# A 3x3 convolution on group-normalised images: both images of a pair in one matmul, rows stored without gaps

## The chip, the cores and the metric

The kernel runs on one core of one Trainium2 chip. The metric is the device time of one execution in microseconds (us). Times of single instructions and waits come from one profiled execution.

## The reference

The input x has 32 images of 192 channels and 56 x 56 points, in fp32. The kernel returns x plus a 3x3 convolution of the group-normalised x (32 groups of 6 channels), with bias:

```python
def _gn(v, G=32, eps=1e-5):
    B_, C_, H_, W_ = v.shape
    g = v.reshape(B_, G, C_ // G, H_, W_)
    m = jnp.mean(g, axis=(2, 3, 4), keepdims=True)
    s = jnp.var(g, axis=(2, 3, 4), keepdims=True)
    return ((g - m) / jnp.sqrt(s + eps)).reshape(v.shape)
# padding 1, stride 1, 192 channels out; weight is (192, 192 * 3 * 3)
x = x + _L0_conv_ref(_gn(x), L0_conv_weight, L0_conv_bias)
```

## The kernel before

**Tiling.** The images go in 16 pairs. A pair is held as three units on 128 partitions: A and B are the first 128 channels of the two images, R is the other 64 channels of both, one image on each half of the partitions. The 56 rows are cut into four steps (`TILES` = 4, 3, 4, 3 tile rows), and a tile row gives 4 output rows (`OUT`). The convolution is a Winograd transform along the height, F(4,3): from 6 input rows come 6 planes (`POINTS`), each plane is convolved along the width by three shifted matmuls, and 4 output rows are combined from the six products. Sixteen-bit accuracy is stretched by splitting planes and weights into a high and a low fp16 part.

**One step k on each engine.**
- VectorE makes the planes of step k+1, unit by unit in the order R, A, B: `differences` (L625), `quads` (L636), `transform` (L648 to L656) into the one buffer `v`. ScalarE then scales `v` to the high fp16 part (`high`, L479), and VectorE writes the low part (`low`, L664). The buffer `v` is used for the next unit when `low` has read it.
- SyncE copies unit R's planes into the stacked operand `st` of each image (`stack`), loads x and stores results. The rows of the next pair are loaded in two parts, early and late (L237 and L242).
- TensorE works in three stages of two chains (one chain is one of the six planes). In each stage it takes the units A, B, R in turn. A chain is 14 matmuls (`terms`). For A and B the stationary operand has 128 output channels; for R each image has 64, and the two matmuls of a pair write the two halves of the partitions. The moving operand is n rows of 56 out of rows of 58 (`WP`) that lie 6 rows apart. Each unit has two PSUM banks of its own. TensorE waits for `low` of A and the stack of image 0 before unit A, and for `low` of B and the stack of image 1 before unit B.
- ScalarE copies each unit's sums out of PSUM after each stage (`copy_stage`, L491). The sums go on accumulating over the stages, so TensorE's next stage of a unit waits for that unit's copy. A copy of stage 0 waits for the `halve` of the step before, one of the later stages for the `rows` of the step before (`rowed`). Between the copies, in a fixed order, stand `high` of the three units and the statistics of the next pair: sums over x (L410) and squares (L426), in steps 0 to 2, and in step 2 the group means (`centre`) and spreads (`deviation`). For the group sums TensorE multiplies with small 0/1 matrices (`average`, L332), once before unit B of stage 0 and once at the start of stage 2 of step 2. GpSimd prepares their operands.
- VectorE also combines the products: `halve` (L672) after stage 1, and in the next step `rows` (L687 to L690) and `add_x` (L698) for each unit. In step 2 it also inverts the deviations (`inverse`, four small operations).

The order on VectorE is written out by hand. In the body of step k it is: `transform` R; `rows` A, `rows` B, `add_x` A; `differences` A, `low` R, `quads` A, `transform` A; `add_x` B, `rows` R; `differences` B, `low` A, `quads` B, `transform` B; `add_x` R, `halve` A, `low` B, `halve` B, `halve` R; `differences` and `quads` R of the step after. Here planes belong to step k+1, `rows` and `add_x` to step k-1, `halve` to step k. ScalarE's order is: `high` R; copies of stage 0 with `high` A behind them; copies of stage 1 with `high` B behind them; copies of stage 2.

## Time and profile before

| | |
|---|---|
| median of 3 runs | 1513.2 us (1512.68 to 1513.95) |
| profiled execution | 1511.88 us, span 1510.1 us |
| TensorE matmuls busy | 1448.2 us, 96% of the span |
| TensorE weight loads busy | 1369.0 us, 91% |
| VectorE busy | 1373.5 us, 91% |
| ScalarE busy | 915.5 us, 61% |
| granted TensorE clock, mean | 0.998 of full speed |

The span runs from the first to the last instruction of the profiled execution. Busy time counts an engine as busy when at least one of its instructions is under way. Times in the rows are microseconds from the span's start unless they are marked ns.

### The profile page before, as it was taken

What the parts mean: (1) busy time and instruction counts of PE and PEld (TensorE: products, weight loads), DVE (VectorE), ACT (ScalarE), POOL (GpSimd) and SP (SyncE); (2) the same over time, 40 slices, a digit from 0 to 9 for tenths busy, and PEclk for the clock granted to TensorE, in tenths of its full rate; (3) what the DMA queues carried; (4) which work ended last, traced back from release to release, by engine and by line L of the source; (5) the groups of instructions that cost most, each with busy time, mean ns of one, the idle gap of its engine ahead of it and who ended that gap; (6) DMA issues with size and microseconds to landing.
All of it is one profiled execution on the core that took longest, in us unless ns stands there. A gap on an engine that the chain in (4) does not pass through costs nothing.

```text
span 1510.1 us, 50141 instructions
## 1 busy us (share of the span) xinstructions
PE 1448.2 (96%) x21648; PEld 1369.0 (91%) x21648; DVE 1373.5 (91%) x2804; ACT 915.5 (61%) x1538; POOL 91.2 (6%) x133
## 2 busy tenths in 40 slices
PE   1499999999999999999999999999999999999998
PEld 0399999999999999999999999999999999999997
DVE  7988989989898998989999898998989899898994
ACT  6275573846648475673947658485674947558332
POOL 1010010101001010010101001010000101001000
PEclk9999999999999999999999999999999999999999
DMA  6454738557385654738556374754728456474542
GB/s 183 125 146 120 224 106 231 133 160 204 78 239 132 187 153 129 228 89 239 144 162 183 93 229 127 206 147 133 229 71 259 132 163 173 116 217 117 132 111 87
DMA packets 85086, 239.31 MB, mean 158 GB/s; under 512 B 14720, under 2 KB 14848, under 8 KB 78720
## 3 DMA queue, kind: packets, MB, share of 16 engines
q1 hardware_dynamic: 84864, 236.10, 56.3%
q8 instruction: 169, 2.77, 0.8%
q14 instruction: 53, 0.43, 0.1%
HBM read 79.17 MB, written 77.07 MB: 103 GB/s over the span
## 4 chain that ended last, share of the span: by engine, by line
PE 83%; DVE 9%; ACT 3%; DMA 2%; issue 1%; SPq 1%; POOL 0%; ACTq 0%; DVEq 0%; POOLq 0%
PE ps L361 83%; DMA out<-xt 1%; DVE va L664 1%; DVE diff L625 1%; DVE xt L698 1%; ACT unread L426 1%; DVE v L651 1%; DVE vr L664 1%; DMA xt<-w_cols 1%; ACT va L479 0%; DVE v L654 0%; DVE rest L672 0%; DMA xt<-x 0%; DVE v L648 0%; ACT unread L410 0%
## 5 line engine op out<-in xcount | busy, mean ns | idle before, releaser
L361 PE MATMUL ps<-va,ua 128*128 128x224 f16 (+3 forms) x13824 | 1093.9, 249 | 19.9 <-DVE va L664 15.7
L361 PEld LDWEIGHTS ps<-va,ua 128*128 128x128 f16 (+1 forms) x13824 | 881.1, 102 | 89.3 <-issue 36.4
L491 ACT ACTIVATE prod<-ps,unscale 128x448 f32<-128x448 f32 (+1 forms) x576 | 325.5, 581 | 369.1 <-PE ps L361 365.2
L361 PE MATMUL ps<-st,ur 128*128 128x224 f16 (+3 forms) x4608 | 487.6, 248 | 0.0
L361 PEld LDWEIGHTS ps<-st,ur 128*128 128x128 f16 (+1 forms) x4608 | 312.8, 102 | 2.8
L361 PE MATMUL ps<-st,us 128*128 128x224 f16 (+3 forms) x1536 | 286.3, 247 | 0.0
L361 PE MATMUL ps<-st,ul 128*128 128x224 f16 (+3 forms) x1536 | 285.8, 247 | 0.0
L664 DVE SCALAR_TENSOR_TENSOR va<-v,rstd,va 128x1008 f16<-128x1008 f32 (+1 forms) x128 | 184.8, 1444 | 95.4 <-ACT va L479 95.2
L479 ACT ACTIVATE va<-v,rstd 128x1008 f16<-128x1008 f32 (+1 forms) x128 | 163.0, 1274 | 112.7 <-DVE v L656 112.6
L698 DVE SCALAR_TENSOR_TENSOR xt<-part,biases,xt 128x896 f32<-128x896 f32 (+1 forms) x192 | 197.4, 1028 | 0.1
L625 DVE TENSOR_TENSOR diff<-xt 128x896 f32<-128x896 f32 (+1 forms) x192 | 185.7, 967 | 0.2
L410 ACT ACTIVATE unread<-xt 128x3136 bf16<-128x3136 f32 x48 | 135.1, 2815 | 19.8 <-DMA xt<-x 19.5
L426 ACT ACTIVATE unread<-xt,neg_mean 128x3136 bf16<-128x3136 f32 x48 | 139.1, 2898 | 0.1
L479 ACT ACTIVATE vr<-v,rstd 128x1344 f16<-128x1344 f32 x64 | 81.7, 1276 | 78.3 <-DVE v L656 76.1
L651 DVE SCALAR_TENSOR_TENSOR v<-diff 128x168 f32<-128x168 f32 (+1 forms) x384 | 120.5, 355 | 0.0
L361 PEld LDWEIGHTS ps<-st,ul 128*128 128x128 f16 (+1 forms) x1536 | 116.2, 102 | 2.4
L672 DVE SCALAR_TENSOR_TENSOR rest<-prod 128x448 f32<-128x448 f32 (+1 forms) x192 | 102.4, 560 | 17.5 <-ACT prod L491 17.5
L361 PEld LDWEIGHTS ps<-st,us 128*128 128x128 f16 (+1 forms) x1536 | 116.4, 102 | 0.9
L648 DVE SCALAR_TENSOR_TENSOR v<-diff 128x448 f32<-128x448 f32 (+1 forms) x192 | 107.5, 560 | 0.0
L636 DVE SCALAR_TENSOR_TENSOR quad<-xt 128x448 f32<-128x448 f32 (+1 forms) x192 | 107.4, 560 | 0.0
L664 DVE SCALAR_TENSOR_TENSOR vr<-v,rstd,vr 128x1344 f16<-128x1344 f32 x64 | 92.2, 1440 | 3.7 <-ACT vr L479 3.7
L654 DVE SCALAR_TENSOR_TENSOR v<-quad,mean 128x224 f32<-128x224 f32 (+1 forms) x192 | 79.8, 416 | 0.0
(74 smaller groups left out, 638.1 us busy)
## 6 DMA issues: line engine op xcount, KB each, us to landing
xt<-x SPq DMA_DIRECT2D x32, 1232.0 KB, 8.9
st<-vr SPq DMA_DIRECT2D x192, 174.0 KB, 3.3
out<-xt SPq DMA_DIRECT2D x64, 448.0 KB, 4.9
st<-vr SPq DMA_DIRECT2D x192, 130.5 KB, 3.5
out<-xt SPq DMA_DIRECT2D x64, 336.0 KB, 4.3
xt<-x SPq DMA_DIRECT2D x32, 616.0 KB, 12.5
out<-xt SPq DMA_DIRECT2D x64, 224.0 KB, 3.0
st<-vr SPq DMA_DIRECT2D x64, 173.9 KB, 3.9
```

Source lines behind the costliest of these rows:

```text
L361: mm = nc.tensor.matmul(ps[at, CHAINS * t + chain, 0:n * W], lhs, tile_of(i, which, kx), start=(stage == 0 and i_term == 0), stop=(i_term ...
L410: nc.scalar.activation(unread[:], x_flat(par, t), ACT.Copy, accum_out=total[:, t:t + 1])\
L426: nc.scalar.activation(unread[:], x_flat(par, t), ACT.Square, bias=neg_mean[:, t:t + 1], accum_out=squares[:, t:t + 1]).then_inc(summed, 1)
L479: nc.scalar.mul(to[:, :, :, 1:1 + W].rearrange("p t s c -> p (t s) c"), v[:, 0:n].rearrange("p t s c -> p (t s) c"), rstd[:, par, t:t + 1])\
L491: nc.scalar.mul(prod[:, t, stage, :, 0:n], ps[:, CHAINS * t:CHAINS * (t + 1), 0:n], unscale[:, c:c + 1])\
L625: nc.vector.tensor_tensor(diff[:, 0:n].rearrange("p t i c -> p (t i c)"), g[:, 2:OUT * n + 2].rearrange("p h c -> p (h c)"), g[:, 0:OUT * ...
L636: nc.vector.scalar_tensor_tensor(quad[:, 0:n].rearrange("p t i c -> p t (i c)"), d12, -4.0, d34, ALU.mult, ALU.add).then_inc(quaded, 1)
L648: nc.vector.scalar_tensor_tensor(v[:, 0:n, 4:6].rearrange("p t i c -> p t (i c)"), d01, -4.0, d23, ALU.mult, ALU.add)
L651: nc.vector.scalar_tensor_tensor(v[:, 0:n, SLOT[i]], diff[:, 0:n, 1], 2.0, diff[:, 0:n, 2], ALU.mult, sign)
L664: nc.vector.scalar_tensor_tensor(view(1), v[:, 0:n].rearrange("p t s c -> p (t s) c"), rstd[:, par, t:t + 1], view(0), ALU.mult, ALU.subtr ...
L672: nc.vector.scalar_tensor_tensor(rest[:, t, :, 0:n], prod[:, t, 0, :, 0:n], 2.0, prod[:, t, 1, :, 0:n], ALU.mult, ALU.subtract).then_inc(h ...
L698: nc.vector.scalar_tensor_tensor(y, part[:, t % 2, 0:n].rearrange("p t i c -> p (t i c)"), biases[:, t // 2:t // 2 + 1], y, ALU.add, ALU.add)\
```

## The change

Rows lie 57 elements apart instead of 58, and in the order slot by slot: all tile rows of one plane stand together, so that the end of one row is the left border of the next. A matmul then reads one run of n x 57 - 1 elements (227 or 170) instead of n runs of 56. The junk column between rows is computed and left out when the sums are copied.

The units A and B are computed together. One matmul takes the rows of both images as two runs (454 or 340 columns) and has 64 output channels; two of them, one for each half of the partitions, replace one matmul of 128 channels for A and one for B. So a stage has the slots `AB_X` and `AB_Y` (the two chains, a PSUM bank each) and R (two banks). In the first step of all, stage 0 of `AB_X` is done one image after the other. The paired products are kept side by side, and `halve`, `rows` and `add_x` have two units, PAIRED (A and B) and SINGLE (R).

The buffers `diff`, `v` and the planes are laid out accordingly, and `part` is now one buffer for all units. The second `average` stands ahead of stage 2's `AB_X`, the first one between `AB_X` and `AB_Y` of stage 0.

```diff
-WP = W + 2
+WP = W + 1
...
-        va = sb("va", [P, 2, 2, 2, MAXT, POINTS, WP], F16)
+        va = sb("va", [P, 2, 2, 2, CELLS], F16)
...
+            def paired(stage, chain, j, images, start):
                 n, kp = TILES[j], j % 2
-                images = (t,) if t != R else (0, 1)
-                couts = slice(0, P) if t != R else slice(P, CH)
+                to = lambda side: ps[side * REST:(side + 1) * REST, chain, 0:2 * n * WP]\
+                    .rearrange("p (i c) -> p i c", i=2)[:, images, 0:n * WP - 1]
+                for i, (lhs, rows_) in enumerate(terms(
+                        stage, chain,
+                        lambda s, part, kx: va[:, kp, images, part, s * n * WP + kx:(s + 1) * n * WP + kx - 1],
+                        lambda s, which, kx: st[:, kp, images, which, s * n * WP + kx:(s + 1) * n * WP + kx - 1])):
+                    for side in (0, 1):
+                        mm = nc.tensor.matmul(to(side), lhs[:, side * REST:(side + 1) * REST], rows_,
...
-                        for t in (A, B, R):
-                            if stage == 0 and t != R:
-                                pe.wait_ge(low_ready[t], k + 1)
-                                pe.wait_ge(stacked[j % 2][t], STACK_INC * (2 * n + j // 2 + 1))
-                            if (j, stage, t) == (2, 0, B) and not last:
-                                average(n + 1, 0)
-                            if (j, stage, t) == (2, 2, A) and not last:
-                                average(n + 1, 1)
-                            if k == 0 and t == A:
-                                pe.wait_ge(weights_ready, stage + 1)
-                            pe.wait_ge(copied[t], STAGES * k + stage + 1)
-                            stage_of_products(stage, t, j)
+                        if stage == 0:
+                            pe.wait_ge(low_ready[A], k + 1)
+                            pe.wait_ge(stacked[j % 2][0], STACK_INC * (2 * n + j // 2 + 1))
+                            if k:
+                                pe.wait_ge(low_ready[B], k + 1)
+                                pe.wait_ge(stacked[j % 2][1], STACK_INC * (2 * n + j // 2 + 1))
+                        if k == 0:
+                            pe.wait_ge(weights_ready, stage + 1)
+                        if (j, stage) == (2, 2) and not last:
+                            average(n + 1, 1)
+                        pe.wait_ge(copied[AB_X], STAGES * k + stage + 1)
...
+                            paired(stage, AB_X, j, slice(0, 2), stage == 0).then_inc(products, 1)
+                        if (j, stage) == (2, 0) and not last:
+                            average(n + 1, 0)
+                        pe.wait_ge(copied[AB_Y], STAGES * k + stage + 1)
+                        paired(stage, AB_Y, j, slice(0, 2), stage == 0).then_inc(products, 1)
+                        pe.wait_ge(copied[R], STAGES * k + stage + 1)
+                        single(stage, j).then_inc(products, 1)
...
-            def copy_stage(stage, k, t, j):
+            def copy_stage(stage, k, slot, j):
...
                 if stage == 0:
-                    act.wait_ge(halved, 3 * k + t + 1)
+                    act.wait_ge(halved, 2 * k + slot // 2 + 1)
                 else:
-                    act.wait_ge(rowed[t], k + 1)
+                    act.wait_ge(rowed[slot // 2], k + 1)
...
                         if behind:
-                            rows(k - 1, A, before[1])
-                            rows(k - 1, B, before[1])
-                            add_x(k - 1, A, *before)
+                            rows(k - 1, PAIRED, before[1])
                         if ahead:
                             differences(k + 1, A, *following)
                             low(k + 1, R, *following)
                             quads(k + 1, A, *following)
                             transform(k + 1, A, *following)
                         if behind:
-                            add_x(k - 1, B, *before)
-                            rows(k - 1, R, before[1])
+                            add_x(k - 1, PAIRED, *before)
                         if ahead:
                             differences(k + 1, B, *following)
                             low(k + 1, A, *following)
                             quads(k + 1, B, *following)
                             transform(k + 1, B, *following)
                         if behind:
-                            add_x(k - 1, R, *before)
-                        halve(k, A, j)
+                            rows(k - 1, SINGLE, before[1])
+                            add_x(k - 1, SINGLE, *before)
                         if ahead:
                             low(k + 1, B, *following)
-                        halve(k, B, j)
-                        halve(k, R, j)
+                        halve(k, PAIRED, j)
+                        halve(k, SINGLE, j)
```

`single` issues unit R's matmuls as before, each of one run. SyncE's stores of A and B both wait for the finished PAIRED unit, and ScalarE's order of copies is the old one with the slots X and Y in the places of A and B.

## Rows read from the trace of the kernel before

**Rows 1.** The page: the busy line of the engines, and the chain that ended last.
```profile
PE 1448.2 (96%) x21648; PEld 1369.0 (91%) x21648; DVE 1373.5 (91%) x2804; ACT 915.5 (61%) x1538; POOL 91.2 (6%) x133
PE 83%; DVE 9%; ACT 3%; DMA 2%; issue 1%; SPq 1%; POOL 0%; ACTq 0%; DVEq 0%; POOLq 0%
```
**Rows 2.** Who waited for whom: us in total, times, longest us.
```profile
DVE va L664 <- ACT va L479: 95.2, 50, 4.6
```
**Rows 3.** Timeline of TensorE: start us, us, operation, count, [idle before].
```profile
422.87 1.07 PE L361 MATMUL ps<-va,ua 128*128 128x224 f16 x9
...
439.91 1.06 PE L361 MATMUL ps<-va,ua 128*128 128x224 f16 x9
...
448.45 0.84 PE L361 MATMUL ps<-va,ua 128*128 128x168 f16 x9
...
452.70 0.86 PE L361 MATMUL ps<-va,ua 128*64 128x168 f16 x18
...
453.77 0.83 PE L361 MATMUL ps<-va,ua 128*64 128x168 f16 x18
...
467.80 1.07 PE L361 MATMUL ps<-va,ua 128*128 128x224 f16 x9
...
485.05 1.05 PE L361 MATMUL ps<-va,ua 128*128 128x224 f16 x9
...
493.58 0.84 PE L361 MATMUL ps<-va,ua 128*128 128x168 f16 x9
...
512.93 1.07 PE L361 MATMUL ps<-va,ua 128*128 128x224 f16 x9
```
**Rows 4.** Timeline of VectorE in the same period.
```profile
441.71 1.27 DVE L664 SCALAR_TENSOR_TENSOR va<-v,rstd,va 128x1008 f16<-128x1008 f32 x1 [1.63 <-ACT va L479]
442.89 1.16 DVE L672 SCALAR_TENSOR_TENSOR rest<-prod 128x448 f32<-128x448 f32 x2
...
449.72 1.14 DVE L698 SCALAR_TENSOR_TENSOR xt<-part,biases,xt 128x896 f32<-128x896 f32 x1
...
452.06 1.62 DVE L664 SCALAR_TENSOR_TENSOR vr<-v,rstd,vr 128x1344 f16<-128x1344 f32 x1 [0.19 <-ACT vr L479]
...
457.60 0.39 DVE L689 SCALAR_TENSOR_TENSOR part<-rest,prod 128x224 f32<-128x224 f32 x1
457.90 0.39 DVE L690 SCALAR_TENSOR_TENSOR part<-prod,rest 128x224 f32<-128x224 f32 x1
...
464.65 1.62 DVE L664 SCALAR_TENSOR_TENSOR va<-v,rstd,va 128x1344 f16<-128x1344 f32 x1
...
488.10 1.27 DVE L664 SCALAR_TENSOR_TENSOR va<-v,rstd,va 128x1008 f16<-128x1008 f32 x1 [3.70 <-ACT va L479]
...
511.44 1.62 DVE L664 SCALAR_TENSOR_TENSOR va<-v,rstd,va 128x1344 f16<-128x1344 f32 x1
```
**Rows 5.** Timeline of ScalarE, `high` of unit R twice in that period.
```profile
450.61 1.41 ACT L479 ACTIVATE vr<-v,rstd 128x1344 f16<-128x1344 f32 x1
...
469.87 1.14 ACT L479 ACTIVATE vr<-v,rstd 128x1008 f16<-128x1008 f32 x1 [1.07 <-DVE v L656]
```
**Rows 6.** Timeline of the late load of x and the sum over it.
```profile
443.61 1.50 SPq L237 DMA_DIRECT2D xt<-x  x2
...
447.05 2.82 ACT L410 ACTIVATE unread<-xt 128x3136 bf16<-128x3136 f32 x1 [0.75 <-DMA xt<-x]
```
**Rows 7.** Timeline of a later period, ScalarE and TensorE.
```profile
740.90 1.14 ACT L479 ACTIVATE vr<-v,rstd 128x1008 f16<-128x1008 f32 x1 [1.07 <-DVE v L656]
...
755.59 0.25 PE L332 MATMUL ps<-pieces,mats 128*128 128x6 bf16 x4 [0.42 <-POOLq L581]
```
**Rows 8.** Timeline of TensorE in the first step.
```profile
59.54 1.07 PE L361 MATMUL ps<-va,ua 128*128 128x224 f16 x9 [2.24 <-DVE va L664]
...
69.50 1.84 PE L361 MATMUL ps<-va,ua 128*128 128x224 f16 x9 [4.12 <-ACT prod L491]
```
**Rows 9.** Groups by form: busy us, mean ns of one | idle before.
```profile
L361 PEld LDWEIGHTS ps<-va,ua 128*64 128x64 f16 x6912 | 297.9, 108 | 31.4 <-issue 18.0
```

More of the change, by code:

```diff
@@ new lines, in terms @@
+            def terms(stage, chain, parts, stacks):
+                s = CHAINS * stage + chain
+                for kx in range(KX):
+                    yield ua[:, 0, s, kx], parts(s, 0, kx)
+                    yield ua[:, 1, s, kx], parts(s, 0, kx)
+                    yield ua[:, 0, s, kx], parts(s, 1, kx)
+                for kx in range(KX):
+                    yield ur[:, s, kx], stacks(s, 0, kx)
+                yield ul[:, s], stacks(s, 0, KX - 1)
+                yield us[:, s], stacks(s, 1, 0)
@@ new lines, in paired @@
+            def paired(stage, chain, j, images, start):
+                n, kp = TILES[j], j % 2
+                to = lambda side: ps[side * REST:(side + 1) * REST, chain, 0:2 * n * WP]\
[6 more added lines that the diff above has]
+                        mm = nc.tensor.matmul(to(side), lhs[:, side * REST:(side + 1) * REST], rows_,
+                                              start=(start and i == 0), stop=(i == TERMS - 1),
+                                              skip_group_check=not (start and stage == 0 and images.start == 0))
+                return mm
@@ new lines, in single @@
+            def single(stage, j):
+                n, kp = TILES[j], j % 2
+                for chain in range(CHAINS):
+                    sides = [terms(stage, chain,
+                                   lambda s, part, kx, i=i: va[:, kp, i, part,
+                                                               s * n * WP + kx:(s + 1) * n * WP + kx - 1],
+                                   lambda s, which, kx, i=i: st[:, kp, i, which,
+                                                                s * n * WP + kx:(s + 1) * n * WP + kx - 1])
+                             for i in (0, 1)]
+                    for i_term, both in enumerate(zip(*sides)):
+                        for i, (lhs, rows_) in enumerate(both):
+                            mm = nc.tensor.matmul(ps[i * REST:(i + 1) * REST, R_BANK + chain, 0:n * WP - 1],
+                                                  lhs[:, P:CH], rows_,
+                                                  start=(stage == 0 and i_term == 0), stop=(i_term == TERMS - 1),
+                                                  skip_group_check=stage > 0)
+                return mm
@@ new lines, in finals, with halve @@
+            def finals(unit, j):
+                return (prod, rest, 2 * TILES[j]) if unit == PAIRED else (prod_r, rest_r, TILES[j])
+            def halve(k, unit, j):
+                held, half, tiles = finals(unit, j)
+                dve.wait_ge(copied[(AB_Y, R)[unit]], STAGES * k + 3)
+                nc.vector.scalar_tensor_tensor(half[:, :, 0:tiles * W], held[:, 0, :, 0:tiles * W], 2.0,
+                                               held[:, 1, :, 0:tiles * W], ALU.mult, ALU.subtract).then_inc(halved, 1)
@@ new lines, in rows @@
+            def rows(k, unit, j):
+                held, half, tiles = finals(unit, j)
+                dve.wait_ge(copied[(AB_Y, R)[unit]], STAGES * k + 4)
+                dve.wait_ge(halved, 2 * k + unit + 3)
+                if unit == SINGLE:
+                    dve.wait_ge(finished[PAIRED], k + 1)
+                at = lambda src: src[:, 0:tiles * W].rearrange("p (t c) -> p t c", c=W)
+                plus1, minus2 = (at(held[:, 1, c]) for c in (0, 1))
+                plus0, minus5 = (at(held[:, 2, c]) for c in (0, 1))
+                minus1, plus2 = (at(half[:, c]) for c in (0, 1))
+                to = part[:, 0:tiles]
@@ L712, in _ @@
                 dve.sem_inc(copied[t], 1)
-                dve.sem_inc(rowed[t], 1)
-            dve.sem_inc(halved, 3)
+            for unit in (PAIRED, SINGLE):
+                dve.sem_inc(rowed[unit], 1)
+            dve.sem_inc(halved, 2)
             for c in (0, 1):
@@ L853, in _ @@
                 body(m, first=m == 0, last=m == PAIRS // 2 - 1)
-            for t in (A, B, R):
-                rows(STEPS * PAIRS - 1, t, STEPS - 1)
-                add_x(STEPS * PAIRS - 1, t, 1, STEPS - 1)
+            for unit in (PAIRED, SINGLE):
+                rows(STEPS * PAIRS - 1, unit, STEPS - 1)
+                add_x(STEPS * PAIRS - 1, unit, 1, STEPS - 1)
 def kernel(x, L0_conv_weight, L0_conv_bias):
```

174 lines of the change are left out of this document (78 added, 96 removed).

## The prediction

> **What bounds the kernel now.** I read the page first: TensorE is busy 96% of the span, VectorE 91%, and the chain that ended last is TensorE's matmuls for 83% [rows 1]. So TensorE sets the end, but VectorE is close behind, and the table of waits says where VectorE's slack is: most of it in front of one operation, `low` (L664) waiting for ScalarE's `high` (L479), 95.2 us in 50 waits [rows 2]. Then I read one period in order of time. A period is one pair of images, four steps j0 to j3 with 4, 3, 4, 3 tile rows; I count from the start of j0 at 422.87. TensorE starts the steps at 0, 25.58, 44.93, 70.71 and the next period at 90.06 [rows 3]; it never stops. That is 8.52 us a stage of four tile rows and 6.45 of three.
>
> Beside it runs a loop that VectorE and ScalarE close. Call "low B" the last planes that a step needs. Low B for j1 ends at 20.11, for j2 at 43.40, for j3 at 66.50, for the next j0 at 90.19 (start plus duration) [rows 4]. The first and third are released by TensorE: stage 2 of the step starts at 17.04, then ScalarE copies unit R, writes `high` B, VectorE writes low B, done 3.07 us later; in j2 the statistics (`deviation`) stand between, 4.32 us after the stage's start at 62.18 [rows 3, 4]. VectorE waits there 1.63 and 3.70 us. The second and fourth come from pure VectorE work: 23.29 us after the one before (0.19 of it a wait, so 23.10) and 23.69 (0.6 of it the four `inverse` steps). These two light and two heavy stretches alternate because VectorE makes the next step's planes while TensorE does this one: the heavy one falls beside TensorE's short step (19.35 us). Low B for j0 is done at 90.19, after the step has started; nothing stalls since unit B starts a third of a stage (2.85 us) into the step. That third is what the change touches.
>
> **The matmuls.** Before, a stage is 84 array slots of 224 (168) moving columns; the 28 slots of unit R are pairs of 64-channel matmuls. After, it is 28 pairs of 454 (340) columns and 28 of 227 (170): 19,068 columns for 18,816, 1.3% more. At 2.4 GHz 18,816 columns are 7.84 us; the stage takes 8.52. A chain of 14 column-half pairs of 168 takes 1.07 us, 76 ns for 70 ns of columns [rows 3], so pairs do run side by side, and the rest is about 1.5 ns for each row of 56, and some 0.2 us a stage for changing form. If the excess goes with the gaps, a pair of 454 in two runs costs 189.2+3, one of 227 94.6+1.5: 28 x 288.3 = 8.1 us, and likewise 6.1 for three tile rows. Bounds: 7.95 and 5.95 with no excess; 8.45 and 6.3 if it stays as a share of columns. I take 8.1 and 6.1, as two gapless runs replace eight gapped rows. TensorE alone would then need 6 x 14.2 + 0.4 = 85.6 us a period instead of 90.06 (the 0.4 are the two averages, which stay 128 wide and now break the form).
>
> A rule speaks against the halves. The Trainium skill, TensorEngine Tiling (Array Packing), Restrictions, says column tiling switches off the fast weight load; by TensorE: Matmul & The Clock Gate, LDWEIGHTS, 64 columns would then take 53 ns, 107 for a pair one behind the other, an estimate from that page by which a pair of three tile rows could not pass faster. Unit R's pairs of 168 columns do pass at 76 ns with both loads [rows 3]: the trace disagrees.
>
> **The waits that move.** Four edits, each read from the code and priced by [rows 4].
> 1. Both images are in one matmul, so low B is due at the step's start, 2.85 us sooner. Cost: the cover of that loop.
> 2. VectorE's finals get larger and fewer. 448 elements pass in 0.54 us, 224 in 0.30, 896 with a bias in 1.07 (next start minus start, and the pair of `rest` at 442.89); so 0.07 fixed and 1.04 ns an element. Right behind low B two halves of 448 (1.07) become one of 896 and one of 448 (1.55): +0.47. Eight row operations of 224 become four of 448: -0.27. Two `add_x` of 896 become one of 1792: -0.13. `halve` A (0.51) moves behind low B. New patterns have runs of 56, as many old ones had; I price them at the same rate.
> 3. `rows` of R, which ended at 458.29, in the middle of VectorE's stretch, now stand after `transform` of B, near its end. But ScalarE's copy of R's stage 1 waits for exactly that (`rowed`), and behind it in ScalarE's queue stands `high` B, on which low B waits. So in a heavy stretch: `rows` of R end, copy about 0.45, `high` B 1.42, low B 1.62. Before, `add_x` R (1.07), `halve` A (0.51) and low B (1.62) ended the stretch.
>    Sum: 23.10 - 1.07 - 0.51 - 1.62 = 19.90; +0.47 - 0.27 - 0.13 = 19.97; + 0.1 + 0.45 + 1.45 + 1.65 = 23.6 us. The stretch gets 0.5 longer, though VectorE has 0.47 less to do.
> 4. Low R of step j2 comes sooner on VectorE, since `add_x` A no longer stands before it: about 8.0 us after low B instead of 8.9. Its `high` ended at 29.15 [rows 5], held up by a sum over x on ScalarE that started at 24.18 when the late rows of x had landed, whose load was issued at 20.74 after a wait for a store [rows 6]. That transfer does not become faster with TensorE. VectorE would come at 27.3 and wait 1.9 us; if the queue runs 0.5 ahead, 1.4. Bounds: 0 and 2.0. I take 1.5.
>
> **First half of a period.** Stage 2 of j0 starts at 16.2, low B at 19.3, plus 23.6, plus the wait of 1.5, plus 0.1 to start TensorE: j2 starts at 44.5. TensorE alone would be there at 42.6.
>
> **Second half.** Now low B ends just before the step does instead of 1.5 us before. ScalarE's `high` R of the next step starts 3.60 us after low B's end in the trace (466.27 to 469.87) [rows 4, 5]; two larger halves make it 3.95, 3.85 after j2's start instead of 2.07. Behind it ScalarE works without a pause through squares, means and spreads, and the second average on TensorE waits for them. A later period shows the link: `high` at 740.90, average at 755.59 with TensorE held 0.42 [rows 7], 14.69 later. So the average comes at 18.5, where TensorE would be ready at 16.3: a stall of 2.2 us a period. Stage 2 starts at about 18.7, low B ends at 22.7 (the statistics follow the average; 22.6 to 23.0), then 0.6 + 23.6 + 0.1: the next period starts 47.0 after j2, where the trace has 45.13.
>
> Period: 44.5 + 47.0 = 91.5, against 90.06: +1.4. Fifteen periods carry statistics and x loads: +21. The last has neither and is bound by 42.9 and then TensorE, 85.6 for 89.7: -4. The first step gains about +1 (image B alone in half form), the tail +1 (larger finals behind the last copies). Sum +19. The profiled execution took 1511.9 us for a span of 1510.1, the median of the runs shown is 1513.2; from the middle of the two I forecast 1531.
>
> **Rivals.**
> A. *TensorE's saving shows* (12%). If my stretches are too long, for instance because stalls let VectorE and ScalarE catch up more than I see, the period is TensorE's 85.6, or 88.9 with the upper matmul costs: 16 x -4.5 gives 1442, 16 x -1.2 about 1495. For: 83% of the chain [rows 1]. Against: low B ended 1.5 us ahead of j2 and after j0's start. It decides once a heavy stretch with its waits is under about 22 us.
> B. *x is no longer awaited* (16%): the load lands 1.5 us earlier, the period is 90.0, and the sum 1511, 1505 with a little less elsewhere. For: the wait was only 0.75 us here. Against: the load hangs on stores and early loads, whose bytes are the same.
> C. *The clock falls in the new stalls* (11%). In the first step a wait of 2.24 us left nine matmuls at 1.07 us, one of 4.12 made them 1.84 [rows 8], the lower level of 1.2 GHz. The new stalls are 2.2 at the average and 1.9 at each of the two starts. A fall in j2 would be hidden by the later wait; one at j0 delays low B: 0.8 us for nine matmuls, about 1.5 in all if the next go likewise. 15 x 1.5 gives 1553. The Trainium skill, TensorE: Matmul & The Clock Gate, HAM oscillation, has idle gaps throttle the array; the trace agrees for the longer gap alone.
> D. *The weight loads bind* (3%). A load of 64 columns lasts 108 ns [rows 9], more than the 72 of a pair of 170 columns. Were nothing of it to overlap, each short step would take 42 x 2 x 36 ns = 3 us more, of which 1.9 are cover: +1.1 twice a period, 1564. The rule of the page weighed above points the same way. Against: the pairs of unit R.
> E. *The loop binds as worked out* (58%): 1531, own range 1519 to 1545 (the wait 0.9 to 2.0, restarts of TensorE 0 to 0.2 a stall).
>
> The range 1504 to 1554 leaves out A, D and about a third of C, some 19%. Within 0.2% (3 us) is what a measurement here cannot tell from none. Faster: A 12, B 7, E 1: 20%. Same: B 5, E 1: 6%. Slower: 74%.
>
> **What would show it.** Right: TensorE's stage at 8.1 and 6.1 us where it runs; waits of TensorE for L664's successor (`low`), at the starts of j0 and j2, and for the pieces at the average, 2 us each period; VectorE with fewer microseconds busy yet waits for ScalarE before low B in every step, not every second; ScalarE's copy of R waiting for `rows`. Step 1 would be wrong if j0 and j2 start with no wait; step 3 if ScalarE's copy of R in the short steps follows TensorE at once; step 4 if `low` R never waits. A slower difference operation (its pattern is new) or `low` on odd 57-element rows would make it worse than said.

## The result and the profile after

The changed kernel takes 1532.1 us (median of 4 runs, 1529.01 to 1533.37) against 1513.2: 1.0123 times the time before, 95% interval 1.0107 to 1.0140. It is slower. Its profiled execution took 1532.66 us for a span of 1530.9. In the experiments below one execution of experiment 5 ran at a granted clock of 0.664 and took 2124 us; the ratio leaves it out.

The page again first: the busy line of the engines, and the chain that ended last [rows 1].
```profile
PE 1415.5 (92%) x21676; PEld 1162.3 (76%) x21676; DVE 1347.7 (88%) x2420; ACT 913.0 (60%) x1538; POOL 86.6 (6%) x133
PE 40%; DVE 30%; ACT 12%; DMA 7%; issue 7%; SPq 3%; POOL 2%; ACTq 0%; POOLq 0%; DVEq 0%
```
Every engine has less to do: TensorE 32.7 us less, VectorE 25.8. But TensorE now stands idle for 115.4 us of the span (1530.9 - 1415.5) and stood for 61.9 before: 53.5 more idle, 32.7 less busy, the span 20.8 longer. And TensorE's share of the chain fell from 83% to 40%: no engine has more to do, the kernel is bound by something else.

Who waited for whom, after (total us, times, longest us):
```profile
DVE va L706 <- ACT va L519: 137.0, 81, 3.5
ACT prod_r L536 <- DVE part L737: 104.7, 31, 5.5
PE ps L344 <- POOLq L626: 50.7, 17, 13.9
DVE vr L706 <- ACT vr L519: 14.4, 12, 3.0
PE ps L388 <- ACT prod_r L536: 6.1, 14, 0.5
```
`low` waits for `high` 81 times instead of 50 [rows 2], in nearly every step now. The second line is new: ScalarE's copy of R waits 31 times for the last of the `rows` of R, once for every heavy stretch. The third is the stall at the second average: two of its 17 waits, together 20.4 us, are those of the program's start, the other 15 are of 2.0 us each. The last: even TensorE waits for that copy of R.

TensorE, one period (start us, us, operation, count, [idle before]), with the starts of two later stages at the end:
```profile
428.31 1.93 PE L371 MATMUL ps<-va,ua 128*64 128x454 f16 x18 [0.85 <-issue]
431.02 1.94 PE L371 MATMUL ps<-va,ua 128*64 128x454 f16 x18
433.74 1.08 PE L388 MATMUL ps<-va,ua 128*64 128x227 f16 x18
435.10 1.08 PE L388 MATMUL ps<-va,ua 128*64 128x227 f16 x18
436.48 1.94 PE L371 MATMUL ps<-va,ua 128*64 128x454 f16 x18
...
452.82 1.50 PE L371 MATMUL ps<-va,ua 128*64 128x340 f16 x18
...
458.95 1.51 PE L371 MATMUL ps<-va,ua 128*64 128x340 f16 x18
...
471.67 1.93 PE L371 MATMUL ps<-va,ua 128*64 128x454 f16 x18 [0.21 <-issue]
...
490.53 0.25 PE L344 MATMUL ps<-pieces,mats 128*128 128x6 bf16 x4 [2.03 <-POOLq L626]
490.71 3.37 PE L371 MATMUL ps<-va,ua 128*64 128x454 f16 x18
...
519.08 1.16 PE L371 MATMUL ps<-va,ua 128*64 128x454 f16 x10
```
A stage of four tile rows takes 8.17 us (428.31 to 436.48) and of three 6.13 (452.82 to 458.95; the next one 6.16), where it was 8.52 and 6.45 [rows 3]. A chain of the paired slots takes 2.71, of R 1.36. A matmul of twice the columns costs twice the time, to 0.01 us: the merging itself gives nothing. Where the 4% come from can be read from unit R, whose matmuls changed in the gaps alone, but for 227 columns instead of 224. In the kernel before:
```profile
428.52 1.08 PE L361 MATMUL ps<-va,ua 128*64 128x224 f16 x18
...
429.93 1.05 PE L361 MATMUL ps<-va,ua 128*64 128x224 f16 x18
```
Its chain took 1.41, and it took 1.48 where the next one, of A, is of the other form (429.93 to 431.41); A's chains took 1.38 to 1.40. So about 0.2 of the 0.35 us a stage come from the rows without gaps, and the rest, an estimate from these starts, from the one form. The steps start at 0, 24.51, 43.36, then 90.77 is the next period; before it was 0, 25.58, 44.93, 90.06.

VectorE in the same period [rows 4]:
```profile
446.57 1.27 DVE L706 SCALAR_TENSOR_TENSOR va<-v,rstd,va 128x1008 f16<-128x1008 f32 x1 [1.87 <-ACT va L519]
447.76 1.08 DVE L719 SCALAR_TENSOR_TENSOR rest<-prod 128x896 f32<-128x896 f32 x1
...
459.71 2.09 DVE L746 SCALAR_TENSOR_TENSOR xt<-part,biases,xt 128x1792 f32<-128x1792 f32 x1
...
467.47 0.40 DVE L737 SCALAR_TENSOR_TENSOR part<-prod_r,rest_r 128x224 f32<-128x224 f32 x1
467.91 1.15 DVE L746 SCALAR_TENSOR_TENSOR xt<-part,biases,xt 128x896 f32<-128x896 f32 x1
469.84 1.62 DVE L706 SCALAR_TENSOR_TENSOR va<-v,rstd,va 128x1344 f16<-128x1344 f32 x1 [0.78 <-ACT va L519]
...
493.36 1.27 DVE L706 SCALAR_TENSOR_TENSOR va<-v,rstd,va 128x1008 f16<-128x1008 f32 x1 [3.52 <-ACT va L519]
```
and ScalarE at the two places that matter [rows 5]:
```profile
467.97 0.54 ACT L536 ACTIVATE prod_r<-ps,unscale 128x336 f32<-128x336 f32 x1 [2.11 <-DVE part L737]
468.41 1.40 ACT L519 ACTIVATE va<-v,rstd 128x1344 f16<-128x1344 f32 x1
...
475.41 1.14 ACT L519 ACTIVATE vr<-v,rstd 128x1008 f16<-128x1008 f32 x1 [1.41 <-DVE v L699]
```
Read the two together from 467.47: the last `rows` of R on VectorE, ScalarE's copy of R, `high` B, `low` B, which ends at 471.46; TensorE starts j2 at 471.67. While ScalarE works through the copy and `high`, VectorE has one `add_x` and then waits 0.78. That chain is the tail of the heavy stretch, and the only reason in this half, in which no x was awaited, for which TensorE waits.

### The profile page after: what moved, and what is told of

The parts are those of the page before. It is cut to its first block, busy times and chain, and to the rows that moved or that the text cites. A ratio compares the mean times of both kernels' runs of the same rounds, so it can differ in the third digit from the quotient of the medians.

```text
span 1530.9 us, 49748 instructions
## 1 busy us (share of the span) xinstructions
PE 1415.5 (92%) x21676; PEld 1162.3 (76%) x21676; DVE 1347.7 (88%) x2420; ACT 913.0 (60%) x1538; POOL 86.6 (6%) x133
## 4 chain that ended last, share of the span: by engine, by line
PE 40%; DVE 30%; ACT 12%; DMA 7%; issue 7%; SPq 3%; POOL 2%; ACTq 0%; POOLq 0%; DVEq 0%
PE ps L371 26%; PE ps L388 13%; DMA out<-xt 4%; DVE diff L671 4%; DVE va L706 3%; ACT unread L466 3%; ACT va L519 3%; DVE vr L706 3%; DVE xt L746 3%; DVE v L695 3%; DMA xt<-x 2%; ACT unread L450 2%; DVE v L697 2%; DVE v L693 1%; DVE v L699 1%
## 5 line engine op out<-in xcount | busy, mean ns | idle before, releaser
L371 PE MATMUL ps<-va,ua 128*64 128x454 f16 (+2 forms) x6930 | 669.7, 337 | 36.2 <-DVE va L706 17.0
L371 PEld LDWEIGHTS ps<-va,ua 128*64 128x64 f16 x6930 | 435.5, 111 | 173.2 <-issue 29.5
L388 PE MATMUL ps<-va,ua 128*64 128x227 f16 (+1 forms) x6912 | 366.3, 249 | 6.2 <-ACT prod_r L536 6.1
L531 ACT ACTIVATE prod<-ps,unscale 128x336 f32<-128x336 f32 (+1 forms) x384 | 220.3, 582 | 203.1 <-PE ps L371 201.4
L388 PEld LDWEIGHTS ps<-va,ua 128*64 128x64 f16 x6912 | 318.0, 110 | 28.4 <-ACT prod_r L536 12.3
L371 PE MATMUL ps<-st,ur 128*64 128x454 f16 (+2 forms) x2310 | 269.3, 336 | 0.0
L371 PEld LDWEIGHTS ps<-st,ur 128*64 128x64 f16 x2310 | 149.5, 111 | 51.1 <-issue 4.4
L746 DVE SCALAR_TENSOR_TENSOR xt<-part,biases,xt 128x1792 f32<-128x1792 f32 (+3 forms) x128 | 184.9, 1444 | 2.3
L519 ACT ACTIVATE va<-v,rstd 128x1008 f16<-128x1008 f32 (+1 forms) x128 | 162.3, 1268 | 23.7 <-DVE v L699 21.8
L388 PE MATMUL ps<-st,ur 128*64 128x170 f16 (+1 forms) x2304 | 167.8, 249 | 0.0
L371 PE MATMUL ps<-st,ul 128*64 128x454 f16 (+2 forms) x770 | 136.4, 335 | 0.0
L371 PE MATMUL ps<-st,us 128*64 128x454 f16 (+2 forms) x770 | 135.7, 334 | 0.0
L388 PEld LDWEIGHTS ps<-st,ur 128*64 128x64 f16 x2304 | 114.3, 109 | 0.0
```

Source lines behind the costliest of these rows:

```text
L371: mm = nc.tensor.matmul(to(side), lhs[:, side * REST:(side + 1) * REST], rows_, start=(start and i == 0), stop=(i == TERMS - 1), skip_grou ...
L388: mm = nc.tensor.matmul(ps[i * REST:(i + 1) * REST, R_BANK + chain, 0:n * WP - 1], lhs[:, P:CH], rows_, start=(stage == 0 and i_term == 0) ...
L519: nc.scalar.mul(planes_of(to, n), v[:, 0:POINTS * n * W].rearrange("p (r c) -> p r c", c=W), rstd[:, par, t:t + 1]).then_inc(high_ready, 1)
L531: nc.scalar.mul(prod[:, stage, slot, 0:2 * n * W].rearrange("p (t c) -> p t c", c=W), ps[:, slot, 0:2 * n * WP].rearrange("p (t c) -> p t ...
L746: nc.vector.scalar_tensor_tensor(y, part[:, 0:finals(unit, j)[2]].rearrange("p (u t) i c -> p u (t i c)", t=n), biases[:, unit:unit + 1], ...
```

## Experiments

All ratios are against the kernel before, with 95% intervals; times are medians. "After" is the changed kernel.

**1. The slowdown without the matmuls.** The kernel before, with nothing of the layout and the matmuls changed; only unit B is awaited at the step's start, and `rows` of R stand behind `transform` of B.
```diff
-                            if stage == 0 and t != R:
-                                pe.wait_ge(low_ready[t], k + 1)
...
+                            if stage == 0 and (t == A or (k == 0 and t == B)):
+                                for i in ((A, B) if k else (t,)):
+                                    pe.wait_ge(low_ready[i], k + 1)
...
                             add_x(k - 1, B, *before)
-                            rows(k - 1, R, before[1])
...
+                            rows(k - 1, R, before[1])
                             add_x(k - 1, R, *before)
```


> The kernel before, matmuls and layout untouched, with two waits as in the changed one: low B and the stack of image 1 awaited at the start of a step, and `rows` of R behind `transform` B. Loop theory: heavy stretches 23.55 instead of 23.10; the first half stays TensorE's 44.93, the average in j2 comes 0 to 0.4 late, low B for the next period ends 0.7 behind TensorE: period +0.8, 1525 us (1520 to 1530), ratio 1.008. Rival (the slowdown comes from the paired matmuls, larger finals or new layout): 1513, ratio 1.000.

Measured: 1529.1 us, 1.0112 (1.0095 to 1.0129). TensorE's step start and its average, and a wait of ScalarE:
```profile
426.64 1.05 PE L361 MATMUL ps<-va,ua 128*128 128x224 f16 x9 [0.43 <-issue]
...
489.30 0.25 PE L332 MATMUL ps<-pieces,mats 128*128 128x6 bf16 x4 [0.54 <-POOLq L582]
...
517.79 1.05 PE L361 MATMUL ps<-va,ua 128*128 128x224 f16 x9 [0.43 <-issue]
```
```profile
ACT prod L492 <- DVE part L691: 93.5, 31, 4.8
```
The period is 91.15 (426.64 to 517.79), the new wait stands there 31 times as in after. Two edits of order give as large a slowdown to a kernel whose matmuls are the old ones; these are edits 1 and 3 of the prediction, without 2 and 4. The slowdown is not made up in the same way, though. Here the first half of a period is TensorE's own 44.92, as before, and the second 46.2 in the mean; in after the halves are 44.16 and 47.41. So the run shows that the loop can bind with the old matmuls, and not that the other edits cost nothing.

**2. `rows` of R back in their old place** (after, else unchanged).
```diff
                             add_x(k - 1, PAIRED, *before)
+                            rows(k - 1, SINGLE, before[1])
                         if ahead:
                             differences(k + 1, B, *following)
...
-                            rows(k - 1, SINGLE, before[1])
                             add_x(k - 1, SINGLE, *before)
```


> The changed kernel with VectorE's rows of the single unit back where the kernel before had them, ahead of the differences of B. Loop theory (low B, `rows`, ScalarE's copy of R and `high` B set the period): in each heavy stretch ScalarE's `high` B no longer waits for rows of R and the copy, so the stretch of 23.6 us becomes about 23.3; two a period, 15 periods: -10 us, about 1521 us, ratio to the kernel before 1.005, and the 105 us that ScalarE's copy of R waits for VectorE are gone. Rival (each stall of TensorE counts by itself): only TensorE's direct waits for the copy of R go, at most 6 us: 1526.

Measured: 1520.2 us, 1.0053 (1.0034 to 1.0071), 12 us under after. TensorE at the starts of j0, j2 and the next j0:
```profile
424.51 1.93 PE L371 MATMUL ps<-va,ua 128*64 128x454 f16 x18 [1.43 <-issue]
...
468.11 1.93 PE L371 MATMUL ps<-va,ua 128*64 128x454 f16 x18 [0.44 <-issue]
...
486.21 0.26 PE L344 MATMUL ps<-pieces,mats 128*128 128x6 bf16 x4 [1.28 <-POOLq L626]
...
514.64 1.93 PE L371 MATMUL ps<-va,ua 128*64 128x454 f16 x18 [1.44 <-issue]
```
Period 90.13 here, 90.67 in the mean. The wait of ScalarE for `rows` is gone. The total is near the 10 us expected, but not for the reason expected, which was 0.3 us in each half:
- In the last period, which awaits no x, the first half is 43.05 for 43.30. In the mean of the others it is 44.14 for 44.16: the 0.25 went into a longer wait for x.
- The second half fell by 0.88, from 47.41 to 46.53. Its heavy stretch gave 0.25 of that. 0.75 are the stall at the average, which fell from 2.03 to 1.28 and was not expected to; 0.1 went back between the average and low B. From `high` R to the first GpSimd operation nothing changed (13.28 us in both kernels); the 0.75 lie in GpSimd's chain, because VectorE's `add_x` no longer falls on it (last section).

So `rows` of R near the end of the stretch cost about 0.25 us a stretch, and moving them back had a second effect that made the total fit. The loop without edit 3 is still longer than TensorE's own work, 6 x (8.17 + 6.15) = 85.9.

**3. The wait for late x taken away.** From the second pair on, ScalarE's sum over unit A of x reads only the rows of the early part; the kernel leaves the last 12 of 56 rows out of those group means.
```diff
-                act.wait_ge(x_loaded[par][t], 2 * UNIT_INC[t] * (m + 1))
+                if t == A:
+                    act.wait_ge(x_early[par], 16 * (m + 1))
...
+                count = (FIRST_ROW[-1] if t == A and p > 0 else H) * W
```


> The changed kernel, but from the second pair on the sum over x of unit A covers the first 44 of 56 rows and so does not await the late load; the group means are taken from that part. Loop theory with the x wait as a term: low R of j1 no longer waits for `high` R; the first half of a period falls from 44.2 on average to 43.3: -12 us, 1520, ratio 1.0045, and all periods have the same j1 of about 18.8 us. Rival (the x load is hidden anyway): 1532.

Measured: 1519.1 us, 1.0042 (1.0027 to 1.0057). 13.0 us under after, 0.87 a period: the wait exists and costs a little over half of the 1.5 that I gave it. In after, j1 takes 18.85 us in the periods without it and up to 21.2 with it; here 18.80 in all. The sum is also shorter by its 12 rows, but where x is not late that gives no more than these 0.05.

**4. `high` B ahead of the copy of R on ScalarE** (after, else unchanged). This tells the loop from everything else: no engine does less, one instruction moves past another, in j2 past two.
```diff
+                        if ahead:
+                            high(k + 1, B, par_n, jn)
                         copy_stage(1, k, R, j)
                         if stats == 2:
                             deviation(p)
-                        if ahead:
-                            high(k + 1, B, par_n, jn)
```


> The changed kernel with one swap in ScalarE's queue: `high` of B ahead of the copy of R's stage 1 (and of `deviation` in j2), nothing else. Loop theory: low B of the light stretches comes 1.7 us (j0) and 2.5 us (j2) earlier, heavy stretches shrink from 23.6 to 22.8 since the copy of R no longer stands between rows and `high` B; the first half of a period gains only 0.9 since ScalarE's wait for x grows in return, the second half is then TensorE's own, average at 18.9 plus 8.2 plus 18.45 = 45.7 (up to 1.7 more where the clock falls) for 47.4. Period -1.5 to -2.6: 1493 to 1510, middle 1503, ratio 0.993. Rival (the new matmul form or the larger finals set the time): no change, 1532.

Measured: 1490.4 us, 0.9852 (0.9837 to 0.9867), already faster than before the change. ScalarE and VectorE in step j0, which starts at 418.32:
```profile
432.66 1.13 ACT L519 ACTIVATE va<-v,rstd 128x1008 f16<-128x1008 f32 x1
433.82 1.27 DVE L706 SCALAR_TENSOR_TENSOR va<-v,rstd,va 128x1008 f16<-128x1008 f32 x1 [0.36 <-ACT va L519]
434.87 0.64 ACT L536 ACTIVATE prod_r<-ps,unscale 128x448 f32<-128x448 f32 x1 [1.08 <-PE ps L388]
```
Low B ends 16.77 into the step instead of 19.53: it no longer needs TensorE's stage 1 to be over. The gain beat the 1503 expected. That figure had allowed for falls of the clock behind the average, up to 1.7 us each; they came in 2 of 15 periods, and in 8 of them the average came 0.5 sooner, 18.4 into j2. In the mean the first half became 1.0 shorter (0.9 expected) and the second 1.85. Two things moved behind `high` B here, the copy of R and in j2 `deviation`; no run parts them.

**5. The squares of B ahead of `high` R in j2** (after, else unchanged; ScalarE then reaches the average sooner, since that square fills a gap before `high` R).
```diff
+                        if stats == 2:
+                            sum_squares(p, p_par, B, 8)
                         if ahead:
                             if jn == 0:
                                 act.wait_ge(rstd_ready, p + 1)
...
-                        if stats == 2:
-                            sum_squares(p, p_par, B, 8)
                         copy_stage(0, k, AB_Y, j)
```


> The changed kernel with the squares of B in step j2 ahead of `high` R in ScalarE's queue instead of behind the first copy; nothing else. Loop theory: ScalarE fills the 3 us in which it waited for VectorE, so its chain to the average is about 3 us shorter, the average comes when TensorE is ready (16.4 instead of 18.9) and low B of j2 with it, 20.8 instead of 22.95; the period falls by about 2.1: 1532 - 32 = 1500 us, ratio 0.991. Unlike the run in which the average was moved on TensorE alone, the thing it waits for comes sooner. Rival (statistics are only a stall of TensorE that the later wait covers, and low B hangs on something else): 1530.

Measured: 1510.3 us, 0.9981 (0.9970 to 0.9992); 21.8 us under after, where 32 were expected. The sum over the average's inputs is a link of the chain, as forecast. The stall of TensorE at the average fell from 2.03 to 0.53 in the same period:
```profile
483.73 0.25 PE L344 MATMUL ps<-pieces,mats 128*128 128x6 bf16 x4 [0.53 <-POOLq L626]
```
It gave two thirds of the gain. ScalarE was still busy with step j1's squares, so that `high` R went from 3.74 to 5.09 us after the start of j2 and the average came at 17.38 instead of the 16.4 expected: the second half gained 1.48 of 2.1. The first half took 0.2 more in the mean, since x was awaited for longer.

**6. Both moves of ScalarE** (4 and 5), on after and on before.

> The changed kernel with both moves in ScalarE's queue: `high` B ahead of the copy of R, and the squares of B in j2 ahead of `high` R. Loop theory: low B is no longer the bound in the second half, which becomes TensorE's own 24.5 + 0.4 + 18.45 = 43.3; the first half stays at about 43.2 (x awaited in some periods). Period 86.5 after 88.2 with the first move alone: 1490 - 25 = 1465 us, ratio 0.968. Rival (one of the two gains hides the other): 1485 or more.

> The kernel before with the same two moves in ScalarE's queue as the run above. Its period is TensorE's 90.06 nearly throughout, so nothing to gain but the few tenths of two periods in which the average was late: 1512 us, ratio 0.998 to 1.000. Rival (the moves help by themselves, whatever the matmuls): below 1500.

Measured: on after 1462.9 us, 0.9672 (0.9654 to 0.9689); on before 1511.5, 0.9995 (0.9985 to 1.0004). The page of the first:
```profile
PE 1394.2 (96%) x21676; PEld 1074.2 (74%) x21676; DVE 1347.6 (92%) x2420; ACT 910.3 (62%) x1538; POOL 106.6 (7%) x133
```
and its two waits that answer to those of after:
```profile
PE ps L344 <- POOLq L626: 21.9, 8, 14.0
DVE va L706 <- ACT va L519: 22.5, 35, 1.2
```
The same two moves are worth 69 us where the loop binds and nothing that can be measured where TensorE does. And the change, whose own worth was +19 us, is worth -49 with them (1462.9 against 1511.5): the saving of the matmuls was real and hidden behind the loop.

**7. The average later** (after, the second average between the slots X and Y of stage 2, meant to let TensorE work on X meanwhile), alone and with both moves.
```diff
-                        if (j, stage) == (2, 2) and not last:
-                            average(n + 1, 1)
                         pe.wait_ge(copied[AB_X], STAGES * k + stage + 1)
...
+                        if (j, stage) == (2, 2) and not last:
+                            average(n + 1, 1)
                         pe.wait_ge(copied[AB_Y], STAGES * k + stage + 1)
```


> The changed kernel with the second average of step j2 moved from ahead of stage 2's first slot to between its first and second slot, so TensorE works 2.7 us more before it can wait for the pieces. Loop theory: TensorE's wait of 2 us a period goes, but low B for the next period still hangs on the average at the same time or 0.2 us later, so the wait comes back at the start of j0: 1532 to 1537 us, ratio 1.012 to 1.016. Rival (each stall of TensorE counts by itself): 15 x 2.1 to 2.5 us less, 1495 to 1500, ratio 0.99.

> The version with both moves in ScalarE's queue, and in addition the second average between the first and second slot of stage 2, the edit that alone cost 25 us on the changed kernel. There it delayed `deviation`, and `high` B behind it, so low B. Here `high` B stands ahead of `deviation`, so by the loop theory the delay meets nothing that is due, and only TensorE's wait for the pieces (stage 2 of j2 starts at 17.1 instead of 16.4, 0.6 us a period) goes: 1463 - 9 = 1454 us, ratio 0.962. Rival (the later average costs by itself): 1463 to 1488.

Measured: alone 1557.2 us, 1.0292 (1.0275 to 1.0309), 25 us over after and outside of what either theory gave; with both moves 1459.3, 0.9642 (0.9628 to 0.9657), 3.6 under the same kernel with the average in its place, where 9 were expected; the two intervals just overlap. Alone, step j2 (which starts at 573.03; all engines):
```profile
573.03 1.32 PE L371 MATMUL ps<-va,ua 128*64 128x454 f16 x11 [0.23 <-issue]
...
590.75 1.54 PE L371 MATMUL ps<-va,ua 128*64 128x454 f16 x14 [0.88 <-ACT prod L531]
...
593.58 0.26 PE L344 MATMUL ps<-pieces,mats 128*128 128x6 bf16 x4
593.87 0.17 ACT L473 ACTIVATE unsummed<-ps 128x3 f32<-128x3 f32 x1 [2.12 <-PE ps L344]
...
595.26 1.12 ACT L519 ACTIVATE va<-v,rstd 128x1008 f16<-128x1008 f32 x1
596.42 1.27 DVE L706 SCALAR_TENSOR_TENSOR va<-v,rstd,va 128x1008 f16<-128x1008 f32 x1 [5.19 <-ACT va L519]
```
The slot X waits itself for ScalarE's copy of stage 1 and starts 17.7 into the step, so the average behind it comes at 20.5 instead of 18.9. ScalarE stands 2.12 us for it with `high` B behind it, and low B ends 24.7 into the step instead of 23.0. The second half grows by that 1.7 or a little more, 1.9 us in the mean of the 14 periods from the second on (49.3 for 47.41). The first half is 0.4 shorter, as x is awaited less, so 1.5 a period remain, 21 us; the first period adds 3.5. I had counted what the move frees on TensorE and not that everything of the loop was queued behind it on ScalarE. With `high` B ahead of `deviation` nothing of the loop stands there, and the same edit costs nothing and may gain a little: the second half is 43.57 for 43.70.

**8. The other two edits of order, once the loop is open.**
```diff
                         if stage == 0:
                             pe.wait_ge(low_ready[A], k + 1)
                             pe.wait_ge(stacked[j % 2][0], STACK_INC * (2 * n + j // 2 + 1))
-                            if k:
-                                pe.wait_ge(low_ready[B], k + 1)
-                                pe.wait_ge(stacked[j % 2][1], STACK_INC * (2 * n + j // 2 + 1))
...
-                        if k == 0 and stage == 0:
+                        if stage == 0:
                             paired(stage, AB_X, j, slice(0, 1), True)
                             pe.wait_ge(low_ready[B], k + 1)
```
That is: the first slot of a step image by image, with B awaited between, as in the kernel before. Beside it, both moves with `rows` of R early, the edit of experiment 2.

> The version with both moves in ScalarE's queue, and in addition the first slot of each step issued one image after the other, image B and its stack awaited only between them (as the changed kernel does in its very first step). Low B is due 1.35 us later, for 14 more pairs of matmuls a step, which by the measured 97 ns for 227 and 194 ns for 454 columns cost nothing. Loop theory: low B was late only in the periods in which x was awaited, so 0.2 to 0.5 us a period: 1463 - 5 = 1458 us, ratio 0.964. Rival (shorter matmuls cost TensorE a fixed time each): 64 x 14 x some 20 ns = 18 us more, 1481.

> The same with image B and its stack awaited 1.35 us into the first slot. By the loop theory low B is late only where x is awaited, and the average no longer stands behind it to swallow the gain: 0.2 to 0.5 us a period less than the run without it, 1450, ratio 0.959. Rival (as in the run before without the late average, it moves nothing): 1454.

> The version with both moves in ScalarE's queue, and in addition `rows` of the single unit back ahead of the differences of B. Alone on the changed kernel this gave 12 us. Loop theory: what it gave there came through ScalarE's copy of R standing ahead of `high` B; with `high` B first this link is gone, so nothing or 0.1 us a period the other way (`high` B then waits 1.2 us longer for VectorE): 1463, range 1461 to 1467. Rival (the late rows cost by themselves): another -10, 1453.

Measured: B later, 1462.2 us, 0.9669 (0.9653 to 0.9685), and with the average late too 1460.7, 0.9651 (0.9635 to 0.9667): no difference from the kernels without it, against 1458 and 1450 expected. The late due time costs nothing when low B is early. `rows` of R early beside both moves: 1483.8, 0.9812 (0.9794 to 0.9829), 21 us *worse*, against 1463 expected. Its step j1, ScalarE and TensorE:
```profile
457.63 1.42 ACT L519 ACTIVATE va<-v,rstd 128x1344 f16<-128x1344 f32 x1 [2.28 <-DVE v L699]
...
459.53 0.85 PE L388 MATMUL ps<-va,ua 128*64 128x170 f16 x18 [0.64 <-ACT prod_r L536]
```
Here `high` B stands first, so what delays `transform` B delays it and the copy of R behind it, and TensorE waits for that: 15 times, 16.2 us in all, against 3 times and 1.3 us with both moves alone. The other 5 us lie in the second half, 44.05 for 43.70; their cause stays open. The edit that gained 12 us with one order of ScalarE loses 21 with the other.

The lowest median is that of the changed kernel with the two moves and the late average: 1459.3 us, 3.6% under the kernel before. In it TensorE's period is 86.55 us (410.17 to 496.72) against 85.9 for its matmuls without the averages.

## Why the prediction was right

The forecast was 1531 (E, the loop binds); the median is 1532.1. The mechanism is the one forecast. That the sum came within about 1 us is in part luck, since terms that were off cancel. Point by point:

- **The matmuls.** Predicted 8.1 and 6.1 us a stage, measured 8.17 and 6.13 to 6.16. The rule on weight loads that I set aside did not show (D): pairs of 170 columns pass at 74 ns with both of their loads.
- **Edit 1, the due time.** It ties TensorE to low B as said: TensorE starts j2 0.21 us after low B's end. The profile does not name `low` there, as the prediction had it, but puts the wait to "issue"; the step starts wait 1.2 us in the mean at j2 and about 1.1 at j0 (44.16 and 47.41, less TensorE's own time, the average and the falls of the clock), where 1.9 each were predicted, in part since TensorE's own first half is 43.0 and not 42.6. Experiment 1 shows it together with edit 3; I did not run it alone in the kernel before. Experiment 8 shows that it costs nothing without the loop.
- **Edit 2, larger finals.** Start to start, the two halves take 1.54 (447.76 to the next operation at 449.30; predicted 1.55), the four paired row operations 2.14 where eight took 2.41 (predicted 0.27 less), the paired `add_x` 1.99 (459.71 to 461.70; predicted 0.13 less than two). The new patterns pass at the old rate. This is read from the rows; no run takes the larger finals away.
- **Edit 3, `rows` of R.** Predicted stretch 23.6 us, measured 23.62 (447.84 to 471.46). That the order costs is shown by experiments 1 and 2, its own share is about 0.25 a stretch.
- **Edit 4, the wait for `high` R behind the sum of x.** Predicted 1.5 a period, measured about 0.9 (13.0 us when taken away; of the 12 waits, 14.4 us in all, nine fall in the periods from the second on, at most 2.3 us each). The mechanism is right, the size 0.6 too large: this term of the sum was mis-sized. The rest of the first half was put 0.36 too small (43.36 without a wait for x, where 43.0 had been added up): low B of j0 comes at 19.53 and not 19.3, and TensorE starts 0.21 behind low B and not 0.1. So the first half is 44.16 us in the mean, not 44.5.
- **The second half.** Predicted 47.0, measured 47.36 to 47.42 in every period. `high` R came 3.74 after the start of j2 (predicted 3.85), but the average 15.12 after it, not 14.69, at 18.86 and not 18.5. 0.38 of the 0.43 are a GpSimd operation that was held for 0.69 us, where one of the same chain was held for 0.31 before, a term I had not seen; experiment 2 shows it (last section). Low B ends 22.96 after the start, predicted 22.7. The two errors of size, -0.35 and +0.4, offset each other; the period is 91.57 (14 periods from 154.78 to 1436.73), predicted 91.5, before 90.10.
- **The ends.** These 14 periods give +20.6 us. The first period adds 2.2 (predicted 2.4), the last one with the tail takes off 2.0 (predicted 3).
- **Rival C, the clock.** It fell, in stage 2 of j2 in 8 of 15 periods, behind the stall at the average: the granted clock is 0.62 of full speed from 490.50 to 495.00, so at the level of 1.2 GHz for most of that time, and 18 matmuls at 490.71 took 3.37 us instead of 1.94. The granted mean is 0.989 against 0.998. It cost nothing that can be seen: in those periods j2 took 28.91 instead of 27.23 and j3 18.50 instead of 20.18, since low B, which is VectorE's and ScalarE's, comes when it comes. The sum is 47.4 both ways. The price of 1553 was for a fall at j0, which did not come. The Trainium skill, TensorE: Matmul & The Clock Gate, HAM oscillation, has gaps throttle the array, and these rows agree. But the same gap of 2.03 one period later (average at 583.65), and one of 2.06 in experiment 4, were followed by 18 matmuls at 1.93; what tells the two apart stays open.
- **Rival A, the saving shows.** It did not, until ScalarE's order let it (experiment 6). The condition named for it, a heavy stretch under about 22 us, was not what did it: from the end of low B to the end of the next the heavy stretches still take 23.8 us and more there. They begin sooner, as low B of j0 ends 16.8 into the step instead of 19.5. That is a second way out of the loop, which the prediction did not see.
- **Rival B, x not awaited.** True of five of these 14 periods, and as shown by experiment 3 it would have been 1519 and not 1511, since 91.57 - 0.87 is still over 90.1.

## What to carry to other kernels

The engine with the largest share of the chain can be a hair ahead of a loop between two others; its saving is then worth only the distance to that loop. Before making it faster, move nothing of the loop later, and look into each in-order queue for what stands ahead of the loop's instructions without belonging to it: one copy out of PSUM, and in one step of four `deviation`, ahead of `high` B were worth 42 us here. Price a moved instruction by what is queued behind its waiter on every engine, and price it again when an order changes, as the late average cost 25 us with one order and nothing with the other, and `rows` of R early gained 12 and lost 21.

## What was not expected of the hardware

A GpSimd operation can last as long as the VectorE operation that runs beside it. VectorE and GpSimd at the second average, after:
```profile
488.92 0.92 DVE L746 SCALAR_TENSOR_TENSOR xt<-part,biases,xt 128x672 f32<-128x672 f32 x1
489.01 0.89 POOL L619 TENSOR_TENSOR remain<-split_spread,pieces 128x4 f32<-128x4 f32 x1
489.96 0.19 POOL L622 CAST pieces<-remain 128x4 bf16<-128x4 f32 x1
```
The operation on 4 elements a partition takes 0.89 us and ends at 489.90, within 0.06 us of VectorE's `add_x` (489.84); the next, as small, takes 0.19. By the starts, which are surer than GpSimd's spans, it is 0.95 us to the next operation. It is so in all 15 periods (0.88 or 0.89). In experiment 2 VectorE's `add_x` comes before it, and the same operation runs while VectorE stands idle, GpSimd and VectorE:
```profile
485.38 0.20 POOL L619 TENSOR_TENSOR remain<-split_spread,pieces 128x4 f32<-128x4 f32 x1
```
```profile
484.25 0.91 DVE L746 SCALAR_TENSOR_TENSOR xt<-part,biases,xt 128x672 f32<-128x672 f32 x1
...
489.17 1.27 DVE L706 SCALAR_TENSOR_TENSOR va<-v,rstd,va 128x1008 f16<-128x1008 f32 x1 [4.01 <-ACT va L519]
```
It takes 0.20 us there, again in all 15 periods, 0.26 to the next start. That is 0.69 of the 0.75 us by which TensorE's stall fell. The Trainium skill, SBUF — State Buffer, section "SBUF: two separate sides", has the two engines share a port under a lock that excludes the other, and these rows agree; which kinds of VectorE operation hold GpSimd they do not tell. GpSimd at the average of the later period of the kernel before [rows 7]:
```profile
754.97 0.51 POOL L579 TENSOR_TENSOR pieces<-remain,pieces 128x4 bf16<-128x4 f32 x1
```
An operation of the same size took 0.51 and ended at 755.48, with VectorE's `halve` on 448 elements, which ran from 754.80 to 755.43. In after the hold stands on the path, because TensorE's stall at the average waits for GpSimd's pieces.

The other point is the size of nothing: putting two images into one matmul of twice the columns saved no time at all on a chain (2.71 us for 14 pairs of 454, 1.36 for 14 of 227), and 64 channels at a time with their two weight loads cost none: 2.71 us for both images, where two chains of 128 channels and 224 columns took 2.78.
